# Transformer block on one core: the front part's masks, x sums, convolution, w_down load and Ln in another order

## What was changed

- The first mask is made after `normalise(0)` ahead of the ordering of the thresholds; `lengths()` moves from ahead of `normalise(0)` to after the last mask.
- The eight x sums and the up scale are spread between the ternary chunks; gate and up chunks are rounded on ScalarE starting before the last sum of up.
- On TensorE `conv()` goes from ahead of `selection` to behind `fold(3)`, `fold(2)` ahead of the total of up, `last_fold()` ahead of `x_transposes(0)`.
- `raw_down` no longer shares with `raw_gate`; it lies in the bytes of the masks and is loaded once `codebook(3)` is done. `fr` (the later transposes) lies there too, so its first write waits for the ternary copy of down.
- The router's load goes ahead, and Ln is applied to the prior of 16 rows before the selection instead of after it; the ScalarE tables are loaded by hand, two in all.
- x scales are made for block 0 alone, then 1 to 3.

```diff
+        with nc.sbuf_tensor("masks", [P, SLOTS, H], F32R) as mask_sb:
+            pass
+        with nc.sbuf_tensor("raw_down", [P, KF, H], F32) as raw_down:
+            pass
         fr = sb("fr", [P, 4, KH * H], F32R)
@@ sync
+            sp.dma_start(rwp[:], router).then_inc(ld_router, 16)
             load_gate(0)
...
-            sp.wait_ge(tern_out, NC)
+            sp.wait_ge(cb_ps, KH)
@@ scalar
-            for k in range(KH):
+            for k in range(KH - 1):
                 weight_sum_up(k)
+            rounded_chunk(0, 0)
+            weight_sum_up(KH - 1)
+            rounded_chunk(0, 1)
+            rounded_chunk(0, 2)
             for c in range(NC):
-                rounded_chunk(0, c)
...
-            x_evacuate(0)
             for k in range(KH):
                 m_high(k)
+            act.wait_ge(conv_ps, 1)
+            act.activation(yexp[:], bank_conv, ACT.Exp, scale=-1.0).then_inc(yexp_done, 1)
...
             weight_sum_down(0)
+            act.preload_act_table_set("silu_and_others")
+            x_evacuate(0)
+            act.wait_ge(b_ps, 1)
+            act.wait_ge(rows_done, 5)
+            act.activation(b_full[0:3 * ZC, :], bank_b[0:3 * ZC, :], ACT.Copy,
+                           scale=two_row[0:3 * ZC, :]).then_inc(b_full_done, 1)
@@ tensor
+            fold(2)
             weight_total(1, bank_total[1], KH)
-            fold(2)
-            conv()
             for k in range(KH + 1):
                 selection(k)
             b_rows()
             fold(3)
+            conv()
...
+            last_fold()
             x_transposes(0)
-            last_fold()
@@ vector
-            lengths()
             normalise(0)
-            masks(0)
+            masks(0, 0, 1)
+            ordered_thresholds()
+            masks(0, 1)
...
             weight_scale(0, bank_total[0])
+            lengths()
             selectors()
-            for b in range(4):
-                x_sum(b)
+            x_sum(0)
             ternary_chunk(0, 0, rounded_by_act=1)
             value(3)
             w_eff(3)
-            for b in range(4, NB):
-                x_sum(b)
+            dve.wait_ge(lp_done, 1)
+            dve.tensor_copy(pr_bc[:], pr.unsqueeze(2).broadcast_to([NE, 2, P])).then_inc(sel_done, 1)
+            x_sum(1)
+            ternary_chunk(0, 1, rounded_by_act=2)
+            x_sum(2)
+            x_sum(3)
+            weight_scale(1, bank_total[1])
...
+            x_sum(6)
+            x_sum(7)
             link(dve.tensor_tensor(ymean[:], ysum[:], len_r[:], ALU.mult))
             dve.tensor_tensor(ytaps[:], ...).then_inc(ymean_done, 1)
```

More of the change, by code:

```diff
@@ L105, in build @@
         xs = sb("xs", [P, NB, H])
-        raw = [sb("raw_gate_down", [P, KF * H]), sb("raw_up", [P, KH * F])]
-        raw_gate = raw[0][:, 0:KH * F].rearrange("p (k f) -> p k f", k=KH)
+        raw = [sb("raw_gate", [P, KH * F]), sb("raw_up", [P, KH * F])]
+        raw_gate = raw[0][:, :].rearrange("p (k f) -> p k f", k=KH)
         raw_up = raw[1][:, :].rearrange("p (k f) -> p k f", k=KH)
-        raw_down = raw[0][:, :].rearrange("p (j h) -> p j h", j=KF)
         cond = sb("cond", [P, KH, H])
@@ L156, in build @@
         delta = sb("delta", [P, KH, H])
+        with nc.sbuf_tensor("masks", [P, SLOTS, H], F32R) as mask_sb:
+            pass
+        with nc.sbuf_tensor("raw_down", [P, KF, H], F32) as raw_down:
+            pass
         fr = sb("fr", [P, 4, KH * H], F32R)
-        mask = [fr[:, i // KH, (i % KH) * H:(i % KH + 1) * H] for i in range(SLOTS)]
+        mask = [mask_sb[:, i, :] for i in range(SLOTS)]
         x1t_h = fr[:, 0:2, :].rearrange("p a (b k e) -> p (a b) k e", b=4, k=KH)
         x1t_l = fr[:, 2:4, :].rearrange("p a (b k e) -> p (a b) k e", b=4, k=KH)
-        table_use = sb("table_use", [P, 1])
         junk = sb("junk", [P, H])
@@ L241, in build @@
         zt = diag_h[0:ZS, :, :]
-        ld_head, ld_exp = sem("ld_head"), sem("ld_exp")
+        ld_head, ld_exp, ld_router = sem("ld_head"), sem("ld_exp"), sem("ld_router")
         ld_cond = [sem(f"ld_cond{k}") for k in range(KH)]
@@ L366, in _ @@
             sp.dma_start(l1ab[:], lora1).then_inc(ld_exp, 16)
-            sp.dma_start(rwp[:], router).then_inc(ld_exp, 16)
             sp.dma_start(b_full[3 * ZC:ZS, :], b_base).then_inc(ld_exp, 16)
-            sp.wait_ge(tern_out, NC)
+            sp.wait_ge(cb_ps, KH)
             for i, (j0, n, rows) in enumerate(DOWN_PARTS):
@@ L403, in _ @@
         def _(act):
-            act.wait_ge(eps_done, 1)
-            act.activation(table_use[:], wsum[:, 0, 0:1], ACT.Exp, scale=0.0)
+            act.preload_act_table_set("natural_log_exp_and_others")
             act.wait_ge(ld_head, 16)
@@ L462, in _ @@
                     delta_out(2)
+                    act.wait_ge(eps_done, 3)
+                    act.wait_ge(ld_router, 16)
+                    act.activation(pr[:, 0:1], pr[:, 0:1], ACT.Ln, bias=eps12[0:NE, 0:1]).then_inc(lp_done, 1)
             def weight_sum_up(k):
@@ L477, in rounded_chunk @@
                                src[:, :, f0:f0 + w], ACT.Copy, scale=winv[:, i:i + 1]).then_inc(tern_int, 1)
-            for k in range(KH):
+            for k in range(KH - 1):
                 weight_sum_up(k)
+            rounded_chunk(0, 0)
+            weight_sum_up(KH - 1)
+            rounded_chunk(0, 1)
+            rounded_chunk(0, 2)
             for c in range(NC):
-                rounded_chunk(0, c)
[L483 to L497, removed]
+                rounded_chunk(1, c)
             def x_evacuate(b):
@@ L558, in x1_high @@
                 act.wait_ge(x1t_ps, b + 1)
+                if b == 0:
+                    act.wait_ge(tern_out, 2 * NC + len(DOWN_PARTS))
                 act.activation(x1t_h[:, b, :, :], bank_down[:].rearrange("p (k e) -> p k e", k=KH),
@@ L569, in _ @@
                     weight_sum_down(1)
+                    weight_sum_down(2)
                     act.wait_ge(ms_ps, 1)
@@ L587, in _ @@
                 if b == 0:
-                    weight_sum_down(2)
                     weight_sum_down(3)
@@ L637, in selection @@
                     pe.wait_ge(sel_done, 2)
-                    pe.wait_ge(ld_exp, 48)
+                    pe.wait_ge(ld_exp, 32)
                 if k < KH:
@@ L888, in _ @@
         def _(dve):
-            links = [0]
+            links, links_x = [0], [0]
             def link(ins):
@@ L898, in _ @@
             dve.memset(warm[:], 0.0).then_inc(eps_done, 1)
-            dve.memset(eps12[:], 1e-12)
+            dve.memset(eps12[:], 1e-12).then_inc(eps_done, 1)
             dve.wait_ge(iota_done, 1)
@@ L920, in _, with ordered_thresholds @@
             dve.wait_ge(inv_done, 1)
[L921 to L927, removed]
+            link(dve.tensor_scalar(inv_part[:], scl_inv[:], DELTA_FACTOR, None, ALU.mult))
+            def ordered_thresholds():
+                dve.tensor_tensor(t(1), t(1), t(3), ALU.min)
+                link(dve.tensor_tensor(t(5), t(5), t(3), ALU.max))
+                dve.tensor_tensor(t(0), t(0), t(1), ALU.min)
+                dve.tensor_tensor(t(6), t(6), t(5), ALU.max)
+                dve.tensor_scalar(t(2), t(2), t(1), t(3), ALU.max, ALU.min)
+                link(dve.tensor_scalar(t(4), t(4), t(3), t(5), ALU.max, ALU.min))
             def normalise(k):
@@ L1047, in _ @@
             w_eff(3)
-            for b in range(4, NB):
-                x_sum(b)
+            dve.wait_ge(lp_done, 1)
[5 more added lines that the diff above has]
+            weight_scale(1, bank_total[1])
+            ternary_chunk(0, 2, rounded_by_act=3)
+            x_sum(4)
+            x_sum(5)
+            dve.wait_ge(sel_ps, 1)
+            dve.tensor_copy(sel_f[:], bank_sel[:, 0:KH * ZL].rearrange("p (k c) -> p k c", k=KH)).then_inc(sel_read, 1)
+            dve.tensor_copy(lg[:, 0:2, :], bank_sel[:, KH * ZL:KH * ZL + 2 * NACT]
+                            .rearrange("p (i a) -> p i a", i=2)).then_inc(sel_read, 1)
+            ternary_chunk(1, 0, rounded_by_act=4)
+            x_sum(6)
+            x_sum(7)
             link(dve.tensor_tensor(ymean[:], ysum[:], len_r[:], ALU.mult))
@@ L1052, in _ @@
                               cw.unsqueeze(2).broadcast_to([P, TAPS, NB]), ALU.mult).then_inc(ymean_done, 1)
[L1053 to L1059, removed]
+            x_max(0, 1)
+            ternary_chunk(1, 1, rounded_by_act=5)
             def x_scales(b0, b1):
@@ L1069, in x_scales @@
                 dve.tensor_scalar(qx[:, o], qx[:, o], QMAX, None, ALU.mult).then_inc(qx_done, 1)
-                dve.wait_ge(qx_done, 1 + b0 // 2)
+                links_x[0] += 1
+                dve.wait_ge(qx_done, links_x[0])
             dve.wait_ge(yexp_done, 1)
@@ L1075, in _ @@
             link(dve.reciprocal(gate[:], yexp[:]))
-            x_scales(0, 2)
+            x_scales(0, 1)
             def x_quantise(b):
@@ L1085, in _ @@
             x_quantise(0)
[L1087 to L1091, removed]
             ternary_chunk(1, 2, rounded_by_act=6)
```

(5 more changed lines are left out.)

## What the kernel has to compute

```python
# layer 0: gated input, 8-bit activations, ternary weights; x is 8 x 128 x 512
y    = einsum('bet,bt->be', x, arange(T) < length) / length
gate = sigmoid(conv5(y))                       # along e
a    = x * gate[:, :, None]
x    = x + bitlinear(silu(bitlinear(a, w_gate)) * bitlinear(a, w_up), w_down)
#   bitlinear: x to int8 by its row's max, w to {-1, 0, 1} by the mean of |w| over the whole matrix
# layer 1: codebook weight, then a base layer and four experts
delta = lora_B @ lora_A * 0.5
wn    = (weight + delta) / exp(scale_log)      # groups of 128
w_eff = codebook[searchsorted(thresholds, wn)] * exp(scale_log) + delta
u     = x @ w_eff.T
alpha = softmax(log(prior + 1e-12) + logits(u)[active])
x     = x + u @ W_base.T + b_base + sum_e alpha_e * 2 * (u @ A_e.T) @ B_e.T
```

## Baseline

| | before |
|---|---|
| time, median of 3 (lowest to highest) | 166.9 us (166.72 to 167.0) |
| profiled execution, its own time | 166.51 us |
| its span | 164.7 us |
| PE busy | 149.1 us (91%) |
| DVE busy | 114.3 us (69%) |
| ACT busy | 98.6 us (60%) |
| granted TensorE clock, mean | 0.957 |

### One profiled run, no edit

The page is one execution under the profiler, slowest core; times in us unless marked ns, Lnnn a source line. Parts: engine busy times, 40 slices in busy tenths (PEclk is TensorE's granted clock), DMA queues, the critical chain, the costliest instruction groups (busy, mean ns, idle before and its releaser), DMA issues.

```text
span 164.7 us, 2290 instructions
## 1 busy us (share of the span) xinstructions
PE 149.1 (91%) x755; PEld 92.9 (56%) x762; DVE 114.3 (69%) x306; ACT 98.6 (60%) x163; POOL 3.2 (2%) x17
## 2 busy tenths in 40 slices
PE   7489999948999997669799999999999999999993
PEld 2166575618937553325355464646455857688783
DVE  2999999999522966897999987879977301116362
ACT  3899997935768489997547484848484611320200
POOL 7000000000000000000000000000000000000000
PEclk9999999996569689999999999999999999999999
DMA  5999999100791000000000000000000000000093
GB/s 187 351 413 414 416 419 394 67 0 4 240 397 47 0 0 0 6 0 0 0 0 4 0 0 0 0 6 0 2 0 0 4 0 0 0 4 0 0 379 130
DMA packets 6543, 15.99 MB, mean 97 GB/s; under 512 B 658, under 2 KB 914, under 8 KB 6532
## 3 DMA queue, kind: packets, MB, share of 16 engines
q1 hardware_dynamic: 6532, 15.85, 25.5%
HBM read 13.76 MB, written 2.10 MB: 96 GB/s over the span
## 4 chain that ended last, share of the span: by engine, by line
PE 70%; DVE 15%; issue 7%; ACT 5%; DMA 2%; ACTq 0%; DVEq 0%
PE bank L754 17%; PE bank L832 14%; PE bank L783 10%; PE bank L670 5%; PE bank L658 3%; PE bank L659 3%; PE bank L692 2%; PE bank L790 2%; DMA head_sb<-in_head 2%; DVE raw_up L1128 2%; PE bank L768 2%; DVE junk L989 2%; ACT tern_d L450 2%; DVE fr L951 1%; PE bank L640 1%
## 5 line engine op out<-in xcount | busy, mean ns | idle before, releaser
L754 PE MATMUL bank<-tern_g,l1ab 128*128 128x464 bf16 (+1 forms) x96 | 23.5, 368 | 2.5 <-ACT l1ab L502 1.4
L754 PE MATMUL bank<-tern_u,l1ab 128*128 128x464 bf16 (+1 forms) x96 | 23.3, 367 | 0.0
L832 PE MATMUL bank<-m_h,fr 128*128 128x512 f32 (+1 forms) x72 | 22.3, 378 | 0.0
L541 ACT ACTIVATE raw_up<-raw_up,hq 128x1376 int16<-128x1376 f32 x8 | 11.5, 1440 | 15.6 <-DVE hq L1138 15.6
L783 PE MATMUL bank<-tern_d,delta 128*128 128x512 bf16 (+1 forms) x81 | 18.8, 379 | 1.6 <-DVE fr L1150 1.0
L1128 DVE TENSOR_TENSOR raw_up<-bank,cond 128x464 f32<-128x464 f32 (+1 forms) x24 | 15.2, 631 | 6.8 <-ACT cond L534 6.5
L534 ACT ACTIVATE cond<-bank,s_g 128x464 f32<-128x464 f32 (+1 forms) x24 | 15.2, 638 | 7.4 <-PE bank L754 7.2
L1131 DVE TENSOR_REDUCE hmax<-raw_up 128x1 f32<-128x464 f32 (+1 forms) x24 | 15.1, 630 | 0.8
L670 PE MATMUL bank<-wbt,cond 128*128 128x512 f32 x32 | 15.4, 627 | 0.0
L754 PEld LDWEIGHTS bank<-tern_u,l1ab 128*128 128x128 bf16 x96 | 9.7, 101 | 9.9 <-issue 1.1
L754 PEld LDWEIGHTS bank<-tern_g,l1ab 128*128 128x128 bf16 x96 | 8.9, 100 | 11.1 <-issue 2.5
(11 more groups left out here) (169 smaller groups left out, 228.9 us busy)
## 6 DMA issues: line engine op xcount, KB each, us to landing
raw_gate_down<-in_w_gate_t SPq DMA_DIRECT2D x4, 688.0 KB, 9.5
raw_up<-in_w_up_t SPq DMA_DIRECT2D x4, 688.0 KB, 13.8
xs<-in_x SPq DMA_DIRECT2D x8, 256.0 KB, 12.5
out_x<-xs SPq DMA_DIRECT2D x7, 256.0 KB, 2.2
raw_gate_down<-in_w_down_t SPq DMA_DIRECT2D x2, 768.0 KB, 5.4
cond<-in_cond_w SPq DMA_DIRECT2D x4, 256.0 KB, 5.8
wbt<-in_w_base_t SPq DMA_DIRECT2D x4, 256.0 KB, 11.4
raw_gate_down<-in_w_down_t SPq DMA_DIRECT2D x2, 512.0 KB, 7.6
```

The source lines that it names most:

```text
L541: act.activation(h_i[:, b % 2, :], hbuf[b % 2], ACT.Copy, scale=hq[:, b:b + 1]).then_inc(hint_done, 1)
L754: mm = pe.matmul(dst[:, 0:w], xq_t[:, b % 2, k, :], w_t[:, k, f0:f0 + w], start=(k == 0), stop=(k == KH - 1))
L832: pe.matmul(bank_y[n_res][:, h0:h1], a[:, b, k, :], m[:, k, h0:h1], start=(n == 0), stop=False)
```

## Expected

The front was taken as bound by TensorE, standing still only for the convolution's wait for the x sums. Terms 3.0 + 2.6 + 0.3 - 1.3 = 4.6 us off 166.9 gave 162.3 us, range 160.6 to 165.0.

## On the chip

The edit saved 3.0% of the run time.

| | before | after |
|---|---|---|
| time, median of 4 (lowest to highest) | 166.81 us (165.22 to 167.0) | 161.38 us (160.56 to 162.36) |
| ratio to before, 95% interval | | 0.9699 (0.9639 to 0.9759) |
| profiled execution: time, span | 166.51 us, 164.7 us | 160.56 us, 158.8 us |
| PE, DVE, ACT busy | 149.1, 114.3, 98.6 us | 146.0, 114.3, 96.4 us |
| granted TensorE clock, mean | 0.957 | 0.979 |

Executions of one kernel differ here by steps of about 1.6 us, together with the mean granted clock (of the four after, two took 160.6 us at 0.979 and two 162.1 to 162.4 us at 0.968), so medians are given with their lowest and highest values; a trace shows one execution, and its own time is given where it is far from the median.

What follows compares the result with a forecast made beforehand.

Steps and rivals of the forecast that it cites:

- The idle time goes, 3.0 us: TensorE ahead of the selection: with the convolution behind the last fold, the selection follows the third fold directly, saving 3.0 us.
- The selection at the high clock, 2.6 us: Selection on TensorE: without the gap its 5.2 us shrink by about half, 2.6 us more; 164.9 us if the clock falls anyway.
- What comes back, 1.3 us: Between last fold and gate_up: evacuations of first transposes (0.60 us) and expert rows (0.68 us) now stand in line, about 1.3 us.
- The low clock over gate_up: At gate_up: convolution and last fold, both tiny products, now adjoin, so the low clock, 0.57 before, stays or lasts slightly longer.
- The table load hidden: On ScalarE: the table load of 1.28 us should be hidden under the last fold.
- The convolution's 2 us "only move": On TensorE: the 3.0 us gap leaves the path, while the convolution's own 2 us are moved, not saved.
- The first mask, 0.3 us: Start of the kernel: the first mask comes a mask earlier, but the thresholds only move behind it, saving 0.3 us.
- The early load of `w_down`: On ScalarE: the w_down sums no longer meet late data, worth nothing or little.
- Later stages carry the gain to the end: After the front: later stages are nearly solid TensorE work, so the front's gain carries to the end.
- The other side: Ahead of gate_up: spread x sums delay the gate, TensorE idles about 5 us at low clock, 168 us; slower given 0.05.

## Afterwards

### Why the prediction was right

It gave 162.3 us, 4.6 us less than before; measured were 161.38 us, 5.4 less (ratio 0.9699, 0.9639 to 0.9759). The main cause of the outcome is what it named: TensorE no longer stands still for the x sums ahead of the selection (3.2 us), and the products behind that place run at the high clock (4.7 us). Putting one wait of 2.45 us back there made the changed kernel take 166.85 us, as slow as before. The missing idle time is needed for this and is not enough: in three traces without it, two with only parts of the new order and one with the old start, the clock kept up over the selection and fell right behind it. Point by point:

- **The idle time goes, 3.0 us.** Right. It was 3.00 us and is gone: fold(2) and what stood behind it take 3.44 instead of 6.67 us. The prior rows that the selection needs were written from 32.56 us, ahead of fold(2)'s end, as worked out.
- **The selection at the high clock, 2.6 us.** It forecast that the selection would halve once no idle time lies ahead of it. The mechanism was right, the size was off, and this is the mis-sized term. The selection itself went from 5.15 to 3.02 us, 2.13 won. But the prediction priced the clock for the selection alone, though the granted clock before was 0.50 over the expert rows, 0.80 over fold(3) and 0.58 over the convolution. These gave 0.88, 0.88 and 0.81 us: the term measures 4.7 us. The idle time is shown to be the cause at the selection: with it filled by products whose result is not used, in the old kernel, the selection took 3.04 us and the kernel 163.97. That run also shows the limit of it: the clock fell all the same behind 4 us of tiny products, and fold(3) took 4.88 us. So the 1.76 us over expert rows and fold(3) are lost when the wait is put back (1.82 and 4.56 us), but its absence alone does not secure them.
- **What comes back, 1.3 us, for two evacuations that now stand ahead of gate_up.** Right in kind, too small. The evacuations of 0.60 and 0.67 us make a wait of 1.35 us ahead of gate_up, and the transposes before it cost 0.28 us more. The low clock over gate_up was called "a little longer": the stretch from the first gate_up to the total of `w_down`, the small product that adds up that matrix's sums, grew from 10.63 to 11.31 us, 0.68 more.
- **The table load hidden.** Right: 45.07 to 46.35 us, under the last fold. The Trainium skill, "ScalarE: Activation LUTs", section "Table sets: the hidden batching unit", says that one set holds both exponential and Ln. This trace agrees: ScalarE's exponentials at 4.18 and 43.40 us and its Ln at 18.62 us run with no load between them. What was not seen is how much the order depends on this. With the convolution and the last fold moved in the old kernel but Ln and its two loads left in place, gate_up waited 2.13 us; with one load less 0.69 us, in part because the last fold was 0.72 us longer there, and the time did not change (164.2 and 164.18 us).
- **The convolution's 2 us "only move".** The convolution moved and shrank from 1.85 to 1.04 us at the high clock. In the changed kernel its new place brought no wait, but only because the last fold went ahead of the transposes. The prediction counted that line of the diff as a cost (evacuations no longer under the last fold) and did not see what it covers. With the convolution alone moved in the old kernel the kernel took 166.19 us (0.9946 of before): TensorE waited 2.36 us for the gate's chain, the last fold took 6.15 us, nearly all at the low clock, and expert rows and fold(3) took 1.7 us more than in the changed kernel. With the last fold moved too it took 164.2 us.
- **The first mask, 0.3 us.** The end of the first codebook moved by only 0.09 us, because the thresholds behind the first mask hold up the second. But with the old start put back the changed kernel took 163.2 us, 1.8 more (medians of four executions each, whose intervals just meet). In that trace 0.47 us are direct, the rest is a lower clock over expert rows, fold(3) and part of the last fold. How the start moves the clock at 38 us is open.
- **The early load of `w_down`, "worth nothing or little".** Right: held back as before, the kernel took 160.74 us.
- **Later stages carry the gain to the end.** Right: from the total of `w_down` on the two kernels take 99.33 and 99.15 us.
- **The other side**, x sums so late that TensorE idles ahead of gate_up: did not come. The taps were made at 41.08 us, and TensorE came to the convolution at 41.80.

In all, the two errors of size go opposite ways: 2.1 us too little for the clock, about 1.0 too little for what comes back. That the second took half of the first away, and left 162.3 within 1 us of the median, is luck. The parts do not add up to the whole one by one, since each run moves the place where the clock falls: the old kernel with convolution, last fold and one table load changed takes 164.2 us. The 2.8 us from there to the changed kernel are covered only roughly: the old start put back costs 1.8 us, and ScalarE's copies of the folded matrix put back behind the evacuations cost 1.0 by medians, 0.6 by the trace. The spreading of the x sums was not tried by itself.

### What to carry to other kernels

A gap on TensorE can have two prices, its own length and the low clock behind it (here 2.7 and 3.2 us for one wait put back); read the granted clock of every stretch up to its recovery, not of the next one alone. When a product that waits is moved, ask what chain hangs on it and what will cover that chain in the new place: here half of the reordering without the other half was worth half a per cent. And do not count on the clock because the gap is gone: look at the trace of the new order.

### What was not expected of the hardware

- The granted clock fell without idle time: with the gap filled it was 1.00 until 42 us and 0.50 at 44 to 46 us, behind convolution and selection, products of 4 to 32 columns. With the convolution alone moved it fell behind the selection as well (0.50 at 38 to 40 us); in the profiled execution of the changed kernel it stood at 1.00 until the last fold had ended. With the old start put back, and the changed kernel's order on TensorE, it was 0.61 at 38 to 42 us.
- One kernel on one chip shows distinct times, 1.5 to 1.7 us apart, with distinct mean clocks: the changed one 160.6 us at 0.979 and 162.1 to 162.4 at 0.968, the one before mostly 165.2 at 0.969 and 166.5 to 167.0 at 0.948 to 0.959. The Trainium skill, "TensorE: Matmul & The Clock Gate", section "What's actually happening", says that one kernel shows differing numbers of slow products at its start from run to run. The runs here agree in that the mean clock of one kernel differs between executions; whether the start makes the difference, they do not show.
- A product of 128x36 f32 that takes 0.11 us at full clock (3.57 us for 32) took 0.19 us nearly all at the low one (6.15 us for 32, granted 0.50 to 0.56), and the selection's 20 products 3.02 us at 1.00 and 5.15 us at 0.50: tiny products with their weight loads scale with the clock too, though less than by two.
